# A fused attention and expert kernel: the ranks of the expert routing are made on GpSimd instead of VectorE

## The chip, the cores and the metric

The kernel runs on the 8 cores of one Trainium2 chip. Each core has five engines that run their own instruction lists: TensorE (PE), VectorE (DVE), ScalarE (ACT), GpSimd (POOL) and SyncE (SP), which here only issues DMAs. The metric is the device time of the slowest core in microseconds. All cores run the same program on two batches each out of 16, and do not exchange data.

## The reference, cut to what matters

```python
x = x + xattn0(layernorm(x), ctx, ctx)            # stage A: 32 query heads of 8, 8 key heads
x = x + moe(layernorm(x), ...)                    # stage B: 8 experts, top 2, and a shared one
x = x + xattn1(layernorm(x), ctx, Wq, Wkv, Wout)  # stage C: 16 heads of 16, causal
x = x + bitffn(layernorm(x), w1, w2)              # stage D: ternary weights, 8-bit activations

def moe(xf, bias, gate_w, w1, w2, w3, sw1, sw2, sw3):
    scores = sigmoid(xf @ gate_w.T)               # 128 tokens x 8 experts
    _, sel = top_k(scores + bias, 2)              # on a tie the lower index wins
    top = take_along_axis(scores, sel)
    for e in the two chosen:                      # the input is scaled by its score
        r = xf * score_e
        routed += (silu(r @ w1[e].T) * (r @ w3[e].T)) @ w2[e].T
    shared = (silu(xf @ sw1.T) * (xf @ sw3.T)) @ sw2.T
```

## The kernel before

One batch of 128 tokens is a tile: the tokens lie on the 128 partitions. A core holds tiles 0 and 1, and both stay in SBUF from their load to their store. All eight experts are computed for all tokens, and the weight of an expert that is not chosen is zero.

The work is cut into parts with names. The letter is the stage: K prepares keys, A is the first attention, B the experts, C the second attention, D the last feed-forward, S and SF turn its weights into ternary ones. A number behind the letter is the step, one behind a point the piece, and the one behind the slash the tile: B3/1 is step B3 of tile 1. Every engine has its own function of that name.

The order is written out by hand for each engine in the table PROGRAMS; `walk` calls the parts in that order. An engine runs its list strictly in order and waits at semaphores. In TensorE's list the number behind @ is the PSUM bank that a part writes; `fill` waits until the former user of that bank is done with it. FILL puts idle matmuls (L301, of ones) ahead of some parts of TensorE, after that wait.

Parts that matter here:

- K1 turns the context keys of both tiles (TensorE L425) and is copied to KA. K2 multiplies context and WkvT for one tile (L434); ScalarE reads it three times (L686 to L688), VectorE once (L1005), and GpSimd's K3 finishes the key stack, which TensorE turns in K3.0 and K3.1 (L439).
- A1h, A1l and A1 build and turn the query stack of the first attention. A2.0 to A2.3 are scores and, on VectorE, their row maxima (L1100); GpSimd splits each maximum in two bf16 numbers (A2, L855 and L856); A3 turns the queries again with them, and is copied out; A4 is the exponential on ScalarE (L710); A5 multiplies by the values and is copied out; A6 turns back, divides and adds to x.
- A0, B0, C0 and D0 are layer norm statistics on VectorE and, under the same name, a root on GpSimd. B0n and C0n normalise on VectorE (L943).
- B1 turns the normed input. B2 on TensorE makes the gate logits and the shared expert (L514), B3 and B4 four experts each (L514, 128x512 float32). On ScalarE B2 is exp and tanh, B3 and B4 tanh scaled by half the score. On VectorE B2 is the routing, B2s, B3 and B4 gate the products (L1141) and multiply by the weight route_c (L1157). B5 turns the result (L533), B6 multiplies by w2T (L544) and adds to x.
- SA1 and SA2 on GpSimd sum |f1| and |f2| into f_sum (L890, L895); S1.0, S1.1 and S2 are their column sums on TensorE (L404, L409), read by VectorE as scales (L1075). SQ1 and SQ2 subtract the scales on GpSimd (L903, L908), and SF1 and SF2 on VectorE (L1087) make the ternary weights that D2 and D4 need. K3, C1 to C10 of the second attention follow the pattern of A.

The routing on VectorE, eleven instructions on 8 or 64 numbers for each token, is this. `other` and `own` are the biased scores spread to 8x8; `before` is 1 where the other expert has the lower index, and is made once by GpSimd's Z2:

```python
chain(v.tensor_tensor(gt[u][:], other, own, ALU.is_gt), wait=False)
chain(v.tensor_tensor(eq[u][:], other, own, ALU.is_equal))
chain(v.tensor_tensor(eq[u][:], eq[u][:], before[:], ALU.mult))
chain(v.tensor_tensor(gt[u][:], gt[u][:], eq[u][:], ALU.add))
chain(v.tensor_reduce(r["rank"], gt[u][:], FREE, ALU.add))
```

An expert is chosen where its rank is under 1.5. `chain` waits after each instruction for its end.

Of the kernel before, what the change touches and what calls it, by code (L numbers as in the profile page):

```python
# [31 lines left out]
P = 128  # L32
# [59 lines left out]
        K2/1@7 K1/0@4 A1.0/0@0 A1.1/0@6 A2.0/0@4 A1.0/1@7 A2.1/0@0 A1.1/1@6 A3.0/0@2 A2.2/0@4 A4.0/0@0 A2.0/1@6 A2.3/0@2  # L92
        A3.1/0@4 A3.2/0@5 A4.1/0@2 A2.1/1@0 A3.3/0@4 A2.2/1@6 A4.2/0@2 A3.0/1@5 A4.3/0@0 A5.0/0@4 A2.3/1@6 A4.0/1@2
        A5.1/0@0 A3.1/1@5 A6.0/0@1 A3.2/1@6 A4.1/1@2 A3.3/1@4 A6.1/0@5 A4.2/1@6 A4.3/1@0 K2/0@4 A5.0/1@3 A5.1/1@2 B1/0@0
        A6.0/1@7 A6.1/1@5 B2/0@0 B3/0@2 B4/0@4 S1.0/0@0 B5.0/0@7 B5.1/0@2 B1/1@6 S1.1/0@3 B2/1@6 B3/1@0 B5.2/0@4
        B6.0/0@3 B6.1/0 B4/1@6 B5.0/1@0 B5.1/1@2 K3.0/0@5 C1/0@4 B6.0/1@0 B5.2/1@2 C2/0@6 K3.1/0@7 B6.1/1 C3.0/0@2
        S2/0@6 C3.1/0@7 K3.0/1@1 C4.0/0@4 C1/1@7 C4.1/0@2 C2/1@7 C5.0/0@0 K3.1/1@6 C5.1/0@5 C3.0/1@3 C6.0/0@0 C3.1/1@6
        C4.0/1@2 C6.1/0@4 C4.1/1@6 C7.0/0@0 C7.1/0 C5.0/1@1 C8/0@0 C5.1/1@4 C6.0/1@2 C9/0@7 C6.1/1@0 C10/0@7 C7.0/1@5
        C7.1/1 C8/1@2 C9/1@2 C10/1@5 D1/0@4 D2.0/0@6 D2.1/0@1 D1/1@4 D2.0/1@1 D2.1/1@2 D3.0/0@3 D3.1/0@7 D4/0@2 D3.0/1@6
        D3.1/1@1 D4/1@5  # L100
# [16 lines left out]
        B5.2/1 C2/0 B6/1 C0/1 C0n/1 S2/0 C4.0/0 C4.1/0 C2/1 C5.1/0 C3.0/1 C3.1/1 SF2.0/0 C4.0/1 C4.1/1 C5.0/1 C8/0
        SF1.3/0 C9/0 SF2.1/0 C10/0 D0/0 SF2.2/0 C8/1 D0m/0 SF2.3/0 D0n/0 C10/1 D0/1 D0m/1 D2.0/0 D2.1/0 D0n/1 D2c.0/0
        D2c.1/0 D2.0/1 D2d.0/0 D2.1/1 D2d.1/0 D2c.0/1 D2c.1/1 D2d.0/1 D2d.1/1 D4/0 D3.1/1 D4/1
# [1170 lines left out]
```

## Time and profile before

| | us |
|---|---|
| median of 3 runs | 101.25 (101.09 to 101.26) |
| the profiled execution | 100.89 |
| its span on the slowest core | 99.1 (cores 98.0 to 99.1) |
| TensorE busy | 86.9 (88%) |
| VectorE busy | 79.5 (80%) |
| ScalarE busy | 56.7 (57%) |
| GpSimd busy | 37.9 (38%) |

The span runs from the first to the last instruction of a core; the profiled time is that of the launch. The stages overlap: A lies between 5 and 31 us, B between 28 and 60, C between 53 and 83, D from 78 on. TensorE's busy time includes 38 idle matmuls, 12.2 us, of which 16 stand at the start. The page puts 66% of the chain that ended last on TensorE, 22% on VectorE and 4% on ScalarE. From 19 us to 64.6 us that chain has only TensorE instructions. The granted clock of TensorE is 1.00 in every window of 10 us but the last.

### The profile page before, as it was taken

The page shows a single profiled execution, that of the slowest core. Times are in us where ns is not written, and L with a number is a line of the kernel's source. Part 1 is how long each engine was busy: PE and PEld are TensorE (multiplying, and loading weights), DVE is VectorE, ACT ScalarE, POOL GpSimd, SP SyncE. Part 2 cuts the span into 40 slices and gives each one's busy share as a digit, 9 for nine tenths or more (in the row PEclk, how much of TensorE's full clock was granted, in tenths as well). Part 3 has the DMA queues.
Part 4 walks back from the last instruction along what each step waited for, and adds up shares of the span by engine and source line. Part 5 has one row for each costly group of instructions (what it writes and reads, how often), then busy time and mean ns, then how long its engine had stood idle before and what let it go on. Part 6 is the DMA issues. An engine that isn't in the chain of part 4 may idle for free.

```text
span 99.1 us, 1912 instructions; the slowest of 8 cores (98.0 to 99.1 us)
## 1 busy us (share of the span) xinstructions
PE 86.9 (88%) x670; PEld 52.5 (53%) x670; DVE 79.5 (80%) x194; ACT 56.7 (57%) x92; POOL 37.9 (38%) x86
## 2 busy tenths in 40 slices
...
GB/s 62 120 127 168 261 179 277 300 274 241 218 197 265 30 0 3 0 0 0 3 0 0 0 7 0 0 7 0 0 0 0 7 3 0 0 0 0 0 53 53
DMA packets 7945, 7.08 MB, mean 71 GB/s; under 512 B 960, under 2 KB 7872, under 8 KB 7936
## 3 DMA queue, kind: packets, MB, share of 16 engines
...
## 4 chain that ended last, share of the span: by engine, by line
PE 66%; DVE 22%; issue 5%; ACT 4%; POOL 1%; POOLq 0%; DVEq 0%
PE pair L514 16%; PE pair L544 8%; PE pair L301 6%; DVE neg_maxA L1100 6%; PE pair L495 4%; PE pair L439 3%; PE pair L570 3%; PE pair L566 3%; DVE qscale L1212 3%; PE pair L618 2%; PE pair L600 2%; PE pair L533 2%; PE pair L502 2%; PE pair L434 2%; PE pair L484 2%
## 5 line engine op out<-in xcount | busy, mean ns | idle before, releaser
L301 PE MATMUL pair<-onesb 128*128 128x512 bf16 x38 | 12.2, 461 | 2.9 <-POOL identb L811 2.1
L710 ACT ACTIVATE PA<-pair 128x1024 f32<-128x1024 f32 x12 | 12.0, 1024 | 2.7 <-PE pair L570 2.1
L1100 DVE TENSOR_REDUCE neg_maxA<-pair 128x8 f32<-128x1024 f32 x8 | 9.3, 1218 | 0.4 <-PE pair L465 0.4
L733 ACT ACTIVATE tB<-pair,route_half 128x128 f32<-128x128 f32 x16 | 4.6, 368 | 8.3 <-PE pair L514 7.4
L301 PEld LDWEIGHTS pair<-onesb 128*128 128x128 bf16 x38 | 4.1, 115 | 8.3 <-issue 5.6
L544 PE MATMUL pair<-w2T,PA 128*128 128x256 f32 x36 | 8.3, 381 | 0.0
L514 PE MATMUL pair<-w1T,xTB 128*128 128x512 f32 x16 | 7.6, 599 | 0.0
L514 PE MATMUL pair<-w3T,xTB 128*128 128x512 f32 x16 | 7.5, 592 | 0.0
L544 PEld LDWEIGHTS pair<-w2T,PA 128*128 128x128 f32 x36 | 6.6, 190 | 0.8
L673 ACT ACTIVATE QA<-pair 128x1024 bf16<-128x1024 bf16 (+1 forms) x8 | 6.3, 813 | 1.0 <-PE pair L452 0.5
L903 POOL TENSOR_TENSOR f<-f,f_scales 128x512 f32<-128x512 f32 x4 | 5.4, 1379 | 1.2 <-DVE f_scales L1075 1.2
L908 POOL TENSOR_TENSOR f<-f,f_scales 128x512 f32<-128x512 f32 x4 | 5.4, 1379 | 0.9 <-DVE f_scales L1075 0.9
L855 POOL CAST query_stackA<-neg_maxA 128x8 bf16<-128x8 f32 x8 | 1.7, 218 | 10.2 <-DVE neg_maxA L1100 10.2
L439 PE MATMUL pair<-identb,query_stackC 128*98 128x128 bf16 x64 | 5.0, 221 | 0.4 <-DVE query_stackC L991 0.3
L673 ACT ACTIVATE OA<-pair 128x512 f32<-128x512 f32 x6 | 3.6, 599 | 2.9 <-PE pair L600 2.2
L1105 DVE TENSOR_REDUCE neg_maxC<-pair 128x8 f32<-128x1024 f32 x4 | 4.9, 1223 | 0.3 <-PE pair L570 0.2
L514 PEld LDWEIGHTS pair<-w3T,xTB 128*128 128x128 f32 x16 | 3.0, 190 | 3.8 <-issue 3.8
L439 PEld LDWEIGHTS pair<-identb,query_stackC 128*98 128x98 bf16 x64 | 4.2, 124 | 1.5 <-issue 0.5
L784 ACT ACTIVATE PA<-PA 128x512 f32<-128x512 f32 x4 | 2.5, 632 | 3.8 <-DVE PA L1205 3.8
L673 ACT ACTIVATE query_stackA<-pair 98x1024 bf16<-98x1024 bf16 x4 | 4.0, 1020 | 1.3 <-PE pair L439 1.3
L1157 DVE SCALAR_TENSOR_TENSOR tB<-pair,route_c,tB 128x128 f32<-128x128 f32 x16 | 4.5, 345 | 0.1
L890 POOL TENSOR_TENSOR f_sum<-f 128x1024 f32<-128x1024 f32 x1 | 2.4, 2380 | 5.4 <-ACT f L665 5.4
...
## 6 DMA issues: line engine op xcount, KB each, us to landing
...
```

What stands on the lines that cost most here:

```text
L301: nc.tensor.matmul(self.banks(part)[:, 0:BANK], onesb[:], onesb[:].unsqueeze(1).broadcast_to([P, BANK // P, P]), start=True, stop=True)
L439: last = transpose(bf(ps)[0:KM1, i * P:(i + 1) * P], src[:, h0 + i, :], identb[:])
L514: last = mm(ps[:, o:o + n], xTB[u][:, c, :], w[c], start=(c == 0), stop=(c == DC - 1))
L544: last = mm(ps[:, 0:D], hTB[u][:, e, :], w_2[:, e, :], start=(e == E), stop=(e == E - 1))
L673: op(dst, src, ACT.Copy).then_inc(S[name][s.tile], 1)
L710: op(dst[:, 8 * j:8 * (j + 1), :], ps[:].rearrange("p (h t) -> p h t", t=P), ACT.Exp, scale=scale).then_inc(S[name][s.tile], 1)
L733: ins = op(tB[u][:, (e0 + i) * HID:(e0 + i + 1) * HID], ps[:, i * HID:(i + 1) * HID], ACT.Tanh, scale=rt["half"][u][:, e0 + i:e0 + i + 1])
L903: g.tensor_tensor(w, w, f1s[:, j % 2 * BANK:(j % 2 + 1) * BANK], ALU.subtract).then_inc(S["f1_over"][0], 1)
L908: g.tensor_tensor(w, w, f2s[:].unsqueeze(1).broadcast_to([P, BANK // D, D]), ALU.subtract).then_inc(S["f2_over"][0], 1)
L1100: v.tensor_reduce(nm, ps[:].rearrange("p (h t) -> p h t", t=P), FREE, ALU.max, negate=True).then_inc(S["maxA"][u], 1)
L1105: v.tensor_reduce(nm, ps[:].rearrange("p (h t) -> p h t", t=P), FREE, ALU.max, negate=True).then_inc(S["maxC"][u], 1)
L1157: ins = v.scalar_tensor_tensor(out=hB[u][:, sl], in0=ps[:, BANK + i * HID:BANK + (i + 1) * HID], scalar=rt["c"][u][:, e0 + i:e0 + i + 1], ...
```

## The change

VectorE's B2 keeps the score, half the score, the biased score and the two comparisons. These now go into the two halves of one tile, `above` (8 x 16), in place of `gt` and `eq`. A new part R on GpSimd does the rest for each tile: the product of score and half score, the tie-break product, a tree of four sums that folds 16 columns to one, the comparison with 1.5 and the weights. VectorE's B3 and B4 wait for the third count of the semaphore `score`, which R gives. VectorE no longer waits for `before_set`.

With it the four tables of PROGRAMS and FILL are written anew, over all stages.

```diff
-        gt = each("gt", [P, E, E])
-        eq = each("eq", [P, E, E])
+        above = each("above", [P, E, 2 * E])
...
+            def R(s, u):
+                r = {n: t[u][:] for n, t in rt.items()}
+                eq = above[u][:, :, E:2 * E]
+                s.wait("score")
+                chain(g.tensor_tensor(r["sel"], r["score"], r["half"], ALU.mult))
+                s.wait("score", 2)
+                chain(g.tensor_tensor(eq, eq, before[:], ALU.mult))
+                n = E
+                while n:
+                    t = above[u][:, :, 0:n]
+                    chain(g.tensor_tensor(t, t, above[u][:, :, n:2 * n], ALU.add))
+                    n //= 2
+                chain(g.tensor_scalar(r["rank"], above[u][:, :, 0], 1.5, None, ALU.is_lt))
+                g.tensor_tensor(r["c"], r["rank"], r["sel"], ALU.mult).then_inc(S["score"][u], 1)
...
-                dve.wait_ge(once["before_set"], 1)
...
-                chain(v.tensor_tensor(gt[u][:], other, own, ALU.is_gt), wait=False)
-                chain(v.tensor_tensor(eq[u][:], other, own, ALU.is_equal))
-                chain(v.tensor_tensor(eq[u][:], eq[u][:], before[:], ALU.mult))
-                chain(v.tensor_tensor(gt[u][:], gt[u][:], eq[u][:], ALU.add))
-                chain(v.tensor_reduce(r["rank"], gt[u][:], FREE, ALU.add))
-                chain(v.scalar_tensor_tensor(out=r["sel"], in0=r["rank"], scalar=1.5, in1=r["score"], op0=ALU.is_lt, op1=ALU.mult))
-                s.wait("score")
-                chain(v.tensor_tensor(r["c"], r["sel"], r["half"], ALU.mult))
+                chain(v.tensor_tensor(above[u][:, :, E:2 * E], other, own, ALU.is_equal), wait=False)
+                v.tensor_tensor(above[u][:, :, 0:E], other, own, ALU.is_gt).then_inc(S["score"][u], 1)
...
+                s.wait("score", 3)
...
-        Z0/0 A0/0 A0/1 A2.0/0 A2.1/0 KV/0 A2.2/0 A2.3/0 A2.0/1 A2.1/1 Z1/0 A2.2/1 A2.3/1 B0/0 Z2/0 SA1/0 B0/1 K3/1 K3/0
+        Z0/0 A0/0 Z1/0 Z2/0 A0/1 A2.0/0 A2.1/0 A2.2/0 KV/0 K3/0 A2.3/0 A2.0/1 A2.1/1 K3/1 A2.2/1 A2.3/1 B0/0 B0/1 R/0
+        SA1/0 R/1 C0/0 SQ1.0/0 SQ1.1/0 SA2/0 SQ1.2/0 SQ2.0/0 C0/1 C4.0/0 SQ1.3/0 C4.1/0 C4.0/1 C4.1/1 SQ2.1/0 SQ2.2/0
```

Three places show what the new order does. Names in these rows end in the number of the tile or of the pair of banks, and x8 is eight instructions alike.

ScalarE after the query stack of tile 0 (query_stackA_0), before:

```order
L673 ACTIVATE query_stackA_0<-xnA_0 128x32x16
L686 ACTIVATE key_stackC_1<-pair3 128x16x2x16
L687 ACTIVATE key_stackC_1<-pair3 128x16x16
L688 ACTIVATE VC_1<-pair3 128x16x16
L673 ACTIVATE query_stackA_1<-xnA_1 128x32x8
L673 ACTIVATE query_stackA_1<-xnA_1 128x32x16
L673 ACTIVATE QA_0<-pair0 128x1024
L673 ACTIVATE QA_0<-pair3 128x1024
L673 ACTIVATE QA_1<-pair3 128x1024 x2
L710 ACTIVATE PA_0<-pair0 128x1024
```

and now:

```order
L672 ACTIVATE query_stackA_0<-xnA_0 128x32x16
L672 ACTIVATE KA<-pair1 128x1024
L685 ACTIVATE key_stackC_1<-pair3 128x16x2x16
L686 ACTIVATE key_stackC_1<-pair3 128x16x16
L687 ACTIVATE VC_1<-pair3 128x16x16
L672 ACTIVATE query_stackA_1<-xnA_1 128x32x8
L672 ACTIVATE query_stackA_1<-xnA_1 128x32x16
L685 ACTIVATE key_stackC_0<-pair0 128x16x2x16
L686 ACTIVATE key_stackC_0<-pair0 128x16x16
L687 ACTIVATE VC_0<-pair0 128x16x16
L672 ACTIVATE QA_0<-pair2 128x1024
```

The copy of K1 to KA has come to ScalarE, and the three reads of K2 for tile 0 (key_stackC_0 twice, VC_0), which before stood behind the last copies of the attention, stand ahead of the first copy of tile 0's turned queries to QA_0; the copy of A1.0/0 has gone to VectorE.

GpSimd behind layer norm B of tile 0, before; SA1 is the sum from f1:

```order
L890 TENSOR_TENSOR f_sum<-f1 128x1024
L872 TENSOR_TENSOR varB_1<-mean_varB_1,eps 128x1
L873 TENSOR_TENSOR rstdB_1<-varB_1,minus_half 128x1
L848 CAST key_stackC_1<-key_restC_1 128x16x2x16
L850 TENSOR_TENSOR key_stackC_1<-key_restC_1,key_stackC_1 128x16x16
L848 CAST key_stackC_0<-key_restC_0 128x16x2x16
L850 TENSOR_TENSOR key_stackC_0<-key_restC_0,key_stackC_0 128x16x16
```

and now:

```order
L871 TENSOR_TENSOR varB_1<-mean_varB_1,eps 128x1
L872 TENSOR_TENSOR rstdB_1<-varB_1,minus_half 128x1
L891 TENSOR_TENSOR route_sel_0<-route_score_0,route_half_0 128x8
L893 TENSOR_TENSOR above_0<-above_0,before 128x8x8
L897 TENSOR_TENSOR above_0<-above_0 128x8x8
L897 TENSOR_TENSOR above_0<-above_0 128x8x4
L897 TENSOR_TENSOR above_0<-above_0 128x8x2
L897 TENSOR_TENSOR above_0<-above_0 128x8
L899 TENSOR_SCALAR route_rank_0<-above_0 128x8
L900 TENSOR_TENSOR route_c_0<-route_rank_0,route_sel_0 128x8
L905 TENSOR_TENSOR f_sum<-f1 128x1024
L891 TENSOR_TENSOR route_sel_1<-route_score_1,route_half_1 128x8
```

The root of tile 1's layer norm B (varB_1, rstdB_1) now stands ahead of the sum, and tile 0's eight routing instructions between the two; K3's stacks have moved to the first attention.

TensorE in the second attention up to the product with the values of tile 0 (C7.0/0, L600). C5.1/0 and C3.0/1 turn query_stackC_0 and query_stackC_1 with the identity; C6.0/0 is the product of query_stackA_0 and KC_0 behind its mask. Before:

```order
L439 MATMUL pair2<-identb,query_stackC_0 98x128 x8
L439 MATMUL pair1<-identb,query_stackC_1 98x128 x8
L566 MATMUL pair0<-maskT,identb 128x512 x2
L570 MATMUL pair0<-query_stackA_0,KC_0 128x128 x8
L439 MATMUL pair3<-identb,query_stackC_1 98x128 x8
L566 MATMUL pair1<-mask,identb 128x512 x2
L570 MATMUL pair1<-KC_1,query_stackA_1 128x128 x8
L566 MATMUL pair2<-maskT,identb 128x512 x2
L570 MATMUL pair2<-query_stackA_0,KC_0 128x128 x8
L566 MATMUL pair3<-mask,identb 128x512 x2
L570 MATMUL pair3<-KC_1,query_stackA_1 128x128 x8
L600 MATMUL pair0<-PA_0,VC_0 32x128 x16
```

and now:

```order
L565 MATMUL pair2<-maskT,identb 128x512 x2
L569 MATMUL pair2<-query_stackA_0,KC_0 128x128 x8
L438 MATMUL pair3<-identb,query_stackC_0 98x128 x8
L438 MATMUL pair0<-identb,query_stackC_1 98x128 x8
L438 MATMUL pair1<-identb,query_stackC_1 98x128 x8
L565 MATMUL pair2<-maskT,identb 128x512 x2
L569 MATMUL pair2<-query_stackA_0,KC_0 128x128 x8
L565 MATMUL pair0<-mask,identb 128x512 x2
L569 MATMUL pair0<-KC_1,query_stackA_1 128x128 x8
L565 MATMUL pair1<-mask,identb 128x512 x2
L569 MATMUL pair1<-KC_1,query_stackA_1 128x128 x8
L599 MATMUL pair2<-PA_0,VC_0 32x128 x16
```

C6.0/0 stood behind C5.1/0 and C3.0/1 and now stands ahead of both; the two turns of tile 1's queries, C3.0/1 and C3.1/1, follow each other.

## Rows read from the trace of the kernel before

**Rows 1.** The page: the span.

```profile
span 99.1 us, 1912 instructions; the slowest of 8 cores (98.0 to 99.1 us)
```

**Rows 2.** Busy time by windows: window, length, then busy PE, PEld, DVE, ACT, POOL.

```profile
20.00:30.00 10.00, 10.00 (x85) 4.47 (x85) 7.17 (x17) 8.96 (x14) 3.98 (x18) 1.00 0.87 233
...
50.00:60.00 10.00, 10.00 (x65) 7.63 (x64) 8.14 (x21) 3.72 (x8) 6.35 (x6) 1.00 0.01 2
```

**Rows 3.** Timeline, start and first attention: start, length, instruction, [idle before <-releaser].

```profile
9.19 0.60 ACT L686 ACTIVATE key_stackC<-pair 128x512 bf16<-128x512 f32 x1 [3.12 <-PE pair L434]
...
10.21 0.95 ACT L673 ACTIVATE query_stackA<-xnA 128x256 bf16<-128x256 f32 x2
...
12.71 2.36 DVE L1100 TENSOR_REDUCE neg_maxA<-pair 128x8 f32<-128x1024 f32 x2
...
13.51 1.94 ACT L673 ACTIVATE QA<-pair 128x1024 bf16<-128x1024 bf16 x2 [0.52 <-PE pair L452]
...
16.03 1.02 ACT L710 ACTIVATE PA<-pair 128x1024 f32<-128x1024 f32 x1 [0.58 <-PE pair L484]
...
24.01 0.60 ACT L673 ACTIVATE QA<-pair 128x512 bf16<-128x512 bf16 x1 [0.37 <-PE pair L475]
...
24.50 2.88 ACT L710 ACTIVATE PA<-pair 128x1024 f32<-128x1024 f32 x3
```

**Rows 4.** Timeline, TensorE, expert stage.

```profile
29.86 0.63 PE L514 MATMUL pair<-sw1T_gateT,xTB 128*128 128x136 f32 x4
...
37.63 1.02 PE L404 MATMUL pair<-f_sum,ones 128*128 128x512 f32 x2
...
48.95 1.98 PE L514 MATMUL pair<-w1T,xTB 128*128 128x512 f32 x4
```

**Rows 5.** Chain that ended last: start, length, what.

```profile
44.62 0.44 PE pair L533 x4
...
53.19 0.45 PE pair L439 x8
53.64 0.22 PE pair L417 x2
...
61.47 0.44 PE pair L566 x2
```

**Rows 6.** Timeline, TensorE, second attention.

```profile
62.29 0.41 PE L417 MATMUL pair<-ident,xnC 128*128 128x128 f32 x2
...
66.48 0.65 PE L439 MATMUL pair<-identb,query_stackC 128*98 128x128 bf16 x8 [0.27 <-DVE query_stackC L991]
...
71.03 1.08 PE L600 MATMUL pair<-PA,VC 128*32 128x128 f32 x32
...
77.45 0.75 PE L600 MATMUL pair<-PA,VC 128*32 128x128 f32 x20
```

**Rows 7.** Timeline, VectorE, routing of tile 0.

```profile
33.13 0.22 DVE L1130 TENSOR_TENSOR eq<-route_v 128x64 f32<-128x64 f32 x1
...
33.38 0.23 DVE L1131 TENSOR_TENSOR eq<-eq,before 128x64 f32<-128x64 f32 x1
...
34.35 0.17 DVE L1136 TENSOR_TENSOR route_c<-route_sel,route_half 128x8 f32<-128x8 f32 x1
```

**Rows 8.** Timeline, GpSimd: small operations, the long sum, the power.

```profile
14.00 0.22 POOL L855 CAST query_stackA<-neg_maxA 128x8 bf16<-128x8 f32 x1 [5.91 <-DVE neg_maxA L1100]
14.30 0.23 POOL L856 TENSOR_TENSOR query_stackA<-neg_maxA,query_stackA 128x8 bf16<-128x8 f32 x1
...
34.37 2.38 POOL L890 TENSOR_TENSOR f_sum<-f 128x1024 f32<-128x1024 f32 x1 [5.44 <-ACT f L665]
...
79.38 0.55 POOL L881 TENSOR_TENSOR qscale<-varD,plus_half 128x1 f32<-128x1 f32 x1
```

**Rows 9.** Timeline, GpSimd's passes over f and a VectorE instruction beside them.

```profile
41.35 4.18 POOL L903 TENSOR_TENSOR f<-f,f_scales 128x512 f32<-128x512 f32 x3 [1.20 <-DVE f_scales L1075]
...
44.33 1.23 DVE L1121 TENSOR_SCALAR route_den<-gate_exp 128x8 f32<-128x8 f32 x1
```

More of the change, by code:

```diff
@@ L91 @@
     "tensor": """
[L92 to L100, printed above, removed]
+        K1/0@2 K2/1@7 A1.0/0@2 K2/0@1 A1.1/0@5 A2.0/0@6 A2.1/0@2 A1.0/1@0 A1.1/1@5 A2.2/0@6 A3.0/0@4 A2.0/1@2 A3.1/0@5
@@ L101 @@
+        C3.1/1@2 C6.1/0@4 C4.0/1@0 C4.1/1@2 C7.0/0@4 C7.1/0 C5.0/1@5 C8/0@0 C5.1/1@3 C6.0/1@4 C9/0@2 C6.1/1@6 C10/0@3
+        C7.0/1@1 C7.1/1 C8/1@6 C9/1@1 C10/1@7 D1/0@2 D2.0/0@7 D2.1/0@4 D1/1@6 D2.0/1@1 D2.1/1@5 D3.0/0@2 D3.1/0@7 D4/0@3
+        D3.0/1@1 D3.1/1@7 D4/1@5
         """,
     "scalar": """
-        A1h/0 K2/1 A1h/1 A1.0/0 A1.1/0 A1.0/1 A1.1/1 A4.0/0 A3.1/0 A3.2/0 A4.1/0 A3.3/0 A4.2/0 A4.3/0 A5.0/0 A4.0/1
-        A5.1/0 A3.2/1 A4.1/1 A4.2/1 A4.3/1 A5.0/1 A5.1/1 K2/0 S1.0/0 B2/0 S1.1/0 B3/0 B4/0 S2.0/0 B2/1 S2.1/0 B5.2/0
@@ L105 @@
-        B3/1 B4/1 C2/0 K3.0/0 K3.1/0 C3.0/0 C3.1/0 K3.0/1 C1/1 C2/1 C5.0/0 K3.1/1 C6.0/0 C6.1/0 C7/0 C5.1/1 C6.0/1
-        C6.1/1 C7/1 C9/1 G/0 D1/0 D2.0/0 D2.1/0 D1/1 D2.0/1 D2.1/1 D3.0/0 D3.1/0 D3.0/1
+        A1h/0 K1/0 K2/1 A1h/1 K2/0 A1.1/0 A1.0/1 A1.1/1 A3.0/0 A3.1/0 A4.0/0 A4.1/0 A4.2/0 A5.0/0 A3.0/1 A4.3/0 A3.1/1
+        A4.0/1 A3.2/1 A4.1/1 A4.2/1 A4.3/1 A5.0/1 A5.1/1 B1/0 S1.0/0 B2/0 S1.1/0 B3/0 S2.0/0 B4/0 B2/1 B5.1/0 S2.1/0
+        B5.2/0 B3/1 B4/1 C2/0 B5.2/1 K3.1/0 C3.1/0 K3.0/1 C1/1 C5.0/0 C2/1 C6.0/0 C3.0/1 K3.1/1 C6.1/0 C7/0 C5.0/1
```

25 lines of the change are left out of this document (15 added, 10 removed).

## The prediction

> **What bounds the kernel now.** I read the page first: the slowest core spans 99.1 us [rows 1], and the profiled execution took 100.89 us, so 1.8 us lie around the span. Busy time by windows comes next: TensorE is busy 10.00 of 10 us in each of the four windows from 20 to 60 us, the first and last of which are shown, while VectorE has 7.17 and 8.14 there [rows 2]. That is the stretch in which the routing lies. The chain that ended last runs on TensorE from 19 to 64.6 us, then hops between TensorE, ScalarE and VectorE. So there are three regimes: an attention start that fills ScalarE, an expert stage bound by TensorE's amount of work, and a latency-bound end. An instruction taken off VectorE in the middle regime shortens nothing by itself. What counts is when that regime starts, how much TensorE work it holds, and how tightly the end is ordered.
>
> **The routing itself.** Per tile VectorE loses five instructions, from the tie-break product at 33.38 to the weights that end at 34.52: 1.14 us, 2.3 for both tiles [rows 7]. None of it lies on the chain, since TensorE works through it; value 0. A gain would need a waiting TensorE, a loss is priced next. GpSimd gets eight instructions per tile: one product of scores, the tie-break, four sums, a comparison, a product. Small GpSimd operations follow each other every 0.30 us (14.00 to 14.30), and the dearest small one there is, the power, takes 0.55 [rows 8]; the trace has none of this 8x8x8 shape. The first of the eight starts while VectorE still compares, so seven steps stand behind the comparisons: 2.1 us at 0.30, 3.9 at 0.55. I take 0.32 (nearest are the small ones; the two 64-wide ones read more), 2.25 us against 1.17 on VectorE.
>
> Who waits for that? In tile 0 the comparisons ended at 33.35 [rows 7]; I expect 33.45. The weights are then there at 35.7. They are wanted by VectorE's product of B3/0, after TensorE's 3.43 us of B3, ScalarE's tanh and a gating pass, about 36.65: 0.9 us of slack. Queued behind R/0 on GpSimd is SA1, one sum of 2.38 us [rows 8], so f_sum comes at 38.1. TensorE wants it for S1.0/0: before, that stood 7.77 us behind B2/0 (29.86 to 37.63) [rows 4]; now B1/1, B2/1, B5.0/0 and B5.1/0 are ahead of it too (0.22 + 0.91 + 0.11 + 0.44), so about 39.7. Slack 1.6 us. Tile 1's R/1 stands behind SA1 and ends near 43, far ahead of its use. Term: 0, from 0 up to the second rival.
>
> **The rewritten order, first attention.** ScalarE's list now has the K1 copy and all reads of K2/0 ahead of the first exponential. Prices: two 1024-column copies 1.94, so 0.97 each; the reads of a K2 1.02 (9.19 to 10.21); a 512-column copy 0.60; the last three exponentials 2.88, so 0.96 each [rows 3]. Up to the last exponential of tile 1 it gains 0.97 + 1.02 and one 512-column copy, and gives up one 1024-column and one 512-column copy: net +1.02 us. The work before sums to 1.02 + 0.95 + 4x0.97 + 6x0.60 + 8x0.96 = 17.1; from 9.19 that ends at 26.3, and the last exponential really ended at 27.38, so 1.0 us was idle (gaps of 0.52, 0.58 and 0.37 are shown, some of them overlapped) [rows 3]. Now K1/0 runs first on TensorE and ScalarE starts 0.45 us earlier, at 8.75, with 18.2 us of work: 26.9 without any gap, 27.9 with the same gaps. I take 27.8, a shift of +0.4, because K2/0's reads fill the 0.52 gap but A1.0/0 must now wait for the K1 copy in its bank. Ends: -0.5 (no gap) and +1.0 (all of the extra work shows). The first maximum on VectorE stays within 0.1 us of 12.71 [rows 3], as the KA copy leaves VectorE but A1h/1 comes later. This shift passes whole into the start of the expert stage, B2/0: 29.86 becomes 30.25.
>
> **Expert stage.** From B2/0 to B4/1 TensorE takes 19.09 us (29.86 to 48.95) without a gap [rows 2, 4]. The same parts stand between them, and C1/0 and B5.0/1 are new there: 0.22 and a quarter of 0.44 [rows 5]. So 19.42, and B4/1 starts at 49.67. I looked for stalls inside: B5.2/0 needs VectorE's B4/0, which now waits behind B5.0/0 and B2/1 and ends near 42.7, where TensorE arrives at 42.7. It fits exactly, and costs up to 0.4 if it does not.
>
> From B4/1 to C1/1 was 13.34 us (48.95 to 62.29) [rows 4, 6]. K3.0/0, C1/0 and B5.0/1 have left (0.45 + 0.22 + 0.11), and C4.1/0 has come in: 0.44 for its mask and 0.45 for its eight products [rows 5]. That is 13.45, so 63.1; but VectorE now takes the maxima of C4.0/0 (1.18 us, half of 2.36 [rows 3]) ahead of normalising xnC/1, and GpSimd has SQ2.0 ahead of its root. By that line C1/1 is at 63.3, **+1.0**.
>
> **Second attention, where it comes back.** C2/1 no longer waits behind C4.1/0 (0.9 us) after C1/1, so the query stack of tile 1 is complete 3.75 us after C1/1 instead of 4.14: C3.0/1 at 67.1 against 66.48, +0.6. There TensorE stood idle (0.27, released by VectorE [rows 6]); C6.0/0 now fills that wait. Before, six parts filled the stretch from C3.0/1 to C7.0/0, 66.48 to 71.03 [rows 6]; C6.0/0, 0.44 + 0.45, has left it, so C7.0/0 starts at 70.75, **-0.3**. After that the turned maxima of C5.1/1 are copied by VectorE, beside ScalarE's C5.0/1, where ScalarE did both; a further 0.25 off up to C7.0/1: 76.9 for 77.45 [rows 6]. **-0.55.**
>
> **The end.** The order from C8/1 on is nearly the same. Four fills more (three before C9/1, one before D1/1) stand in waits that are longer. The Gelu table is loaded after D1/0 instead of before it, 1.28 us in which tile 0's first product is on VectorE. D3.0/1 and D3.1/1 swap engines at equal length. Value 0 each; if C9/1's fills did not fit, at most 0.65.
>
> **Sum.** +0.40 (start) +0.33 (two parts moved in) +0.27 (to C1/1) -0.38 (C2/1 earlier) -0.92 (C6.0/0 into the wait, rounding) -0.25 (C5.1/1) = -0.55 us. The span goes from 99.1 to 98.55, the profiled time from 100.89 to 100.34, and the median of three from 101.25 to **100.7**. By the ends of the start term, -0.9 to +0.6 further, it is 99.8 to 101.3.
>
> **Rivals.**
>
> *Attention slips whole.* ScalarE was idle only 1.0 us in 18, and each of those gaps was a handover that the new order does not remove. Then the extra 1.02 us shows and is not caught up, since TensorE has no gap until 64. Time 100.7 + 0.6 = 101.3, no change. For it: every bank of the new order has a former user to wait for. Against it: K2/0's reads can fill a gap.
>
> *GpSimd is slow at the ranks, and SA1 behind them is late.* The place is S1.0/0 on TensorE, which waits in order for f_sum. With p us a step, f_sum is there at 33.45 + 7p + 2.38; TensorE wants it at 39.7, so it decides from p = 0.55, the price of the power [rows 8], and the kernel ends slower than before from p = 0.63. At 0.8 the stall is 1.7 us: **102.4**. For it: strided 8x8x8 reads are in no row. Against it: the 128x8 ones cost 0.22.
>
> *Port.* route_den, of the form that takes 0.17 in tile 0, took 1.23 us at 44.33 and ended with the third of GpSimd's passes at 45.5 [rows 9]: VectorE waited for the pass in hand. C0n/0 is such an instruction, and now stands right behind S1.1, whose end also releases SQ1.0 (1.39 us a pass [rows 9]). If the pass wins, xnC/0 is at 49.9 instead of 48.8, TensorE wants it at 49.45 and stalls 0.5 to 0.6: 101.25, no change. The Trainium skill, SBUF — State Buffer, section "Who interferes with whom", says that the pair of ports shared by VectorE and GpSimd is an exclusive lock which the first to issue keeps for its whole instruction; by that rule moving work to GpSimd can cost VectorE more than it spares, and the trace agrees in that one row.
>
> *Attention does not slip and the second attention packs better.* ScalarE near its gapless 26.9: 100.7 - 0.9 = **99.8 to 100.3**. For it: the second attention of before has ordered waits that I removed only where I could see them.
>
> **Chances.** Forecast (100.3 to 101.0) 0.40; better packing 0.15; attention slips 0.20 (101.05 to 101.6); slow ranks 0.13 (101.6 to 102.6); port 0.07; something in no list 0.05, on the slow side. A measurement of this kernel can tell about 0.2% from no change, 0.2 us. Faster: 0.40 + 0.15 = 0.55. Within 0.2%: 0.13 of the attention case and 0.07 of the port, 0.20. Slower: 0.07 + 0.13 + 0.05 = 0.25. The range 99.7 to 101.9 holds the first two cases, the slipping attention, the port and the nearer part of slow ranks, and leaves about 0.2 out.
>
> **What would show it.** The last exponential of tile 1's first attention at 27.8 and the first L513 matmul at 30.25 (start term); the first matmul of B4/1 at 49.7 without a TensorE gap since; eight GpSimd steps 0.3 apart and no wait at S1.0/0; C1/1 at 63.3, C7.0/0 at 70.75, C7.0/1 at 76.9. I am wrong if TensorE shows gaps between 30 and 60 us, if the ranks take over 4 us, or if C7.0/1 comes later than 77.4.

## The result

The kernel after takes **100.69 us** (median of 6 runs, 100.38 to 100.79), the kernel before 101.08 in the same rounds (6 runs, 100.88 to 101.26): a ratio of 0.9955, with a 95% interval of 0.9933 to 0.9977. That is 0.45% faster, small but larger than the 0.2% that can be told from nothing. 100.7 was forecast, from 101.25 before. Some of that agreement is luck: the forecast gain was 0.55 us, and the measured one is 0.39 between the medians and 0.45 by the ratio, since the kernel before was itself 0.17 faster here than in the runs that the forecast started from.

The profiled execution took 100.74 us. The page, against [rows 1] and the busy sums of before (VectorE 79.5 us, GpSimd 37.9):

```profile
span 99.0 us, 1921 instructions; the slowest of 8 cores (98.0 to 99.0 us)
...
PE 87.8 (89%) x671; PEld 53.4 (54%) x672; DVE 74.5 (75%) x182; ACT 57.5 (58%) x94; POOL 41.9 (42%) x102
```

Five us have left VectorE, four have come to GpSimd, and the span is 0.1 us shorter. Neither number explains the other.

Busy time by windows, core 0, which answers to [rows 2]:

```profile
20.00:30.00 10.00, 9.76 (x97) 4.73 (x94) 7.60 (x17) 8.40 (x13) 3.69 (x13) 1.00 0.92 266
...
50.00:60.00 10.00, 10.00 (x56) 7.42 (x55) 7.87 (x19) 4.49 (x12) 7.04 (x6) 1.00 0.01 2
```

TensorE is still full or nearly so from 20 to 60 us, so only the stretches around that can give or take time.

**A clock to read by.** Absolute times of two executions can't be compared to 0.1 us here. In both kernels sixteen fills precede TensorE's first real matmul (of K2/1 before, of K1/0 after), which then starts between 7.10 and 8.13 us before and between 7.46 and 8.49 after, depending on the core. Timelines of TensorE after, core 7 and core 0 (start, length, instruction):

```profile
2.13 5.50 PE L300 MATMUL pair<-onesb 128*128 128x512 bf16 x16 [2.13 <-POOL identb L810]
7.46 0.61 PE L424 MATMUL pair<-identb,key_stackA 128*128 128x128 bf16 x8
```

```profile
2.13 6.52 PE L300 MATMUL pair<-onesb 128*128 128x512 bf16 x16 [2.13 <-POOL identb L810]
8.49 0.61 PE L424 MATMUL pair<-identb,key_stackA 128*128 128x128 bf16 x8
```

Counted from that first real matmul the eight cores agree within 0.1 us all the way to the end. (In a few executions below half of the chip was granted a lower clock for a while; of those the other cores are read.) The medians over the cores, in us from it:

| first matmul of | before | after | shift | forecast shift |
|---|---|---|---|---|
| B2/0, the expert stage | 21.73 | 21.90 | +0.17 | +0.40 |
| B4/1 | 40.83 | 41.22 | +0.39 | +0.73 |
| C1/1 | 54.17 | 54.93 | +0.76 | +1.00 |
| C7.0/0 | 62.88 | 62.77 | -0.11 | -0.30 |
| C7.0/1 | 69.31 | 68.68 | -0.63 | -0.55 |
| end of C10/1's addition | 75.14 | 74.67 | -0.47 | -0.55 |
| end of the last addition | 88.80 | 88.34 | **-0.46** | -0.55 |

The shape is the forecast one: late by the middle, early at the end. The same places on TensorE in absolute time, core 0, for [rows 4] and [rows 6]:

```profile
30.37 0.63 PE L513 MATMUL pair<-sw1T_gateT,xTB 128*128 128x136 f32 x4
...
39.82 1.02 PE L403 MATMUL pair<-f_sum,ones 128*128 128x512 f32 x2
...
49.69 1.88 PE L513 MATMUL pair<-w1T,xTB 128*128 128x512 f32 x4
...
63.40 0.41 PE L416 MATMUL pair<-ident,xnC 128*128 128x128 f32 x2 [0.36 <-DVE xnC L958]
...
71.25 1.08 PE L599 MATMUL pair<-PA,VC 128*32 128x128 f32 x32
...
77.15 1.08 PE L599 MATMUL pair<-PA,VC 128*32 128x128 f32 x32
```

The ranks of tile 0 on GpSimd, which answer to [rows 7] and [rows 8]:

```profile
33.23 0.20 POOL L891 TENSOR_TENSOR route_sel<-route_score,route_half 128x8 f32<-128x8 f32 x1
33.51 0.45 POOL L893 TENSOR_TENSOR above<-above,before 128x64 f32<-128x64 f32 x1
34.03 1.23 POOL L897 TENSOR_TENSOR above<-above 128x64 f32<-128x64 f32 x4
...
35.69 0.20 POOL L900 TENSOR_TENSOR route_c<-route_rank,route_sel 128x8 f32<-128x8 f32 x1
35.85 2.38 POOL L905 TENSOR_TENSOR f_sum<-f 128x1024 f32<-128x1024 f32 x1
```

The weights are there at 35.89, 2.38 us after the product of L893 began: seven steps, 0.34 apart. VectorE wants them at 36.81, and f_sum (38.23) is wanted at 39.82.

In the end two VectorE instructions (SF2.1 and SF2.2) take 2.34 us, against 0.68 for one by itself, beside three passes of GpSimd. Core 0:

```profile
75.76 2.34 DVE L1102 SCALAR_TENSOR_TENSOR f2q<-f,f2q 128x512 bf16<-128x512 f32 x2
78.03 0.41 DVE L1187 TENSOR_TENSOR x<-pair,x 128x256 f32<-128x256 f32 x1
...
79.88 0.25 DVE L1181 RECIPROCAL rlC<-pair 128x16 f32<-128x16 f32 x1
```

```profile
73.22 3.73 POOL L923 TENSOR_TENSOR f<-f,f_scales 128x512 f32<-128x512 f32 x3
```

L1181 is C8/1; TensorE had ended the matmuls that it reads at 79.61.

### The profile page after: what moved, and what is told of

Same layout as the page of the kernel before. It is cut to its first block, busy times and chain, and to the rows that moved or that the text cites. A ratio compares the mean times of both kernels' runs of the same rounds, so it can differ in the third digit from the quotient of the medians.

```text
span 99.0 us, 1921 instructions; the slowest of 8 cores (98.0 to 99.0 us)
## 1 busy us (share of the span) xinstructions
PE 87.8 (89%) x671; PEld 53.4 (54%) x672; DVE 74.5 (75%) x182; ACT 57.5 (58%) x94; POOL 41.9 (42%) x102
## 4 chain that ended last, share of the span: by engine, by line
PE 58%; DVE 29%; issue 5%; POOL 4%; ACT 2%; POOLq 0%; DVEq 0%
PE pair L513 16%; PE pair L543 8%; PE pair L300 7%; PE pair L494 4%; DVE neg_maxA L1115 4%; PE pair L438 4%; DVE neg_maxC L1120 3%; DVE qscale L1220 3%; POOL f L923 2%; DVE f2q L1102 2%; PE pair L555 2%; PE pair L532 2%; DVE PA L1213 2%; PE pair L403 2%; PE pair L416 2%
## 5 line engine op out<-in xcount | busy, mean ns | idle before, releaser
L300 PE MATMUL pair<-onesb 128*128 128x512 bf16 x40 | 13.0, 467 | 2.4 <-POOL identb L810 2.1
L672 ACT ACTIVATE QA<-pair 128x512 bf16<-128x512 bf16 (+1 forms) x8 | 5.8, 763 | 0.8 <-PE pair L474 0.8
L1148 DVE SCALAR_TENSOR_TENSOR tB<-tB,pair 128x512 f32<-128x512 f32 (+1 forms) x6 | 3.3, 549 | 2.6 <-ACT tB L732 2.5
L672 ACT ACTIVATE OA<-pair 128x512 f32<-128x512 f32 x5 | 3.0, 597 | 3.4 <-PE pair L599 2.4
L854 POOL CAST query_stackC<-neg_maxC 128x8 bf16<-128x8 f32 x4 | 1.5, 365 | 7.0 <-DVE neg_maxC L1120 7.0
```

The costliest lines, as they stand in the source:

```text
L300: nc.tensor.matmul(self.banks(part)[:, 0:BANK], onesb[:], onesb[:].unsqueeze(1).broadcast_to([P, BANK // P, P]), start=True, stop=True)
L672: op(dst, src, ACT.Copy).then_inc(S[name][s.tile], 1)
```

## The experiments

The theory: the ranks on GpSimd cost nothing in the new order and are what lets it work; the loss up to C1/1 is work moved ahead of it, and the gain comes from C6.0/0 in TensorE's wait. The rivals: the order gains and the ranks are indifferent; the gain lies elsewhere in the second attention; or the difference is only where the clock put the start. The last is settled by the table: counted from the start, each of the eight cores ends 0.4 to 0.5 us earlier than any did before. Places below are in us from each core's first real matmul, as in the table.

**The order alone.** The tables after, with R taken out of GpSimd's and its work back in VectorE's B2, as before.

```diff
-        ... B0/0 B0/1 R/0 SA1/0 R/1 C0/0 ...
+        ... B0/0 B0/1 SA1/0 C0/0 ...
```

> The new order of all engines, with the ranks back on VectorE inside B2. My theory: the ranks are worth nothing where they stood before, but the new order puts VectorE's B2/1 ahead of its B4/0, so that tile 1's ranks (1.14 us) now delay tile 0's last expert product. In the changed kernel that product ends at 42.6 us and TensorE's B5.2/0 wants it at 42.8; 1.14 us more makes TensorE wait about 0.9 us, and nothing absorbs a gap there. So 0.9 us slower than the changed kernel, 101.5, and about 0.4 slower than before. The rival (only the order brings the gain, the place of the ranks does not matter): the changed kernel's time, 100.7. A second rival (VectorE is short of time everywhere): more than 2.3 us slower than the changed kernel.

Ratio 1.0475 (1.0425 to 1.0524): 5.6 us slower than the kernel after by its places (end 93.90), all of it between B2/0 and B4/1 on every core, where 0.9 was expected. VectorE, GpSimd and TensorE, core 0:

```profile
33.16 2.36 DVE L1150 SCALAR_TENSOR_TENSOR route_sel<-route_rank,route_score 128x8 f32<-128x8 f32 x1
...
35.75 0.41 DVE L958 TENSOR_SCALAR xnB<-x,mean_varB,rstdB 128x256 f32<-128x256 f32 x1
...
33.15 2.35 POOL L905 TENSOR_TENSOR f_sum<-f 128x1024 f32<-128x1024 f32 x1 [0.86 <-ACT f L664]
...
36.31 0.41 PE L416 MATMUL pair<-ident,xnB 128*128 128x128 f32 x2 [2.41 <-DVE xnB L958]
36.56 3.40 PE L513 MATMUL pair<-w1T,xTB 128*128 128x512 f32 x4
39.76 2.10 PE L513 MATMUL pair<-w3T,xTB 128*128 128x512 f32 x4
...
47.42 0.63 PE L532 MATMUL pair<-ident,tB 128*128 128x128 f32 x4 [1.10 <-DVE tB L1172]
```

Three things in a row. SA1 began 0.01 us before route_sel, which then took 2.36 us for its usual 0.17, as long as SA1. xnB of tile 1 stood behind it, and TensorE idled for 2.41 us. Then its clock fell to the lower level (a granted clock of 0.50 in each microsecond from 37 to 40), and four matmuls that take 1.88 took 3.40. Against the kernel after: B1/1 2.57 later, then 1.73 for the slow matmuls, then 1.26 before B5.2/0; together 5.56.

**The order alone, with SA1 held.** As above, and SA1 waits until VectorE's weights are there.

```diff
+                s.wait("score", 2)
                 g.tensor_tensor(f_sum[:], f1[:, 0, :], f1[:, 1, :], ALU.add)
```

> The order of the kernel after with the ranks back on VectorE, as in the first run, but GpSimd's sum of 2.35 us (SA1) starts only once VectorE's weights are done, so that no pass of GpSimd stands beside route_sel. Theory (the 5.6 us of the first run were 1 us of VectorE time without slack, plus a lock of 2.4 us that let TensorE go idle and its clock fall): 0.9 to 1.3 us slower than the kernel after, ratio to before 1.004 to 1.009, no gap of TensorE before B1/1, route_sel 0.2 us long. Rival (the new order cannot do without GpSimd's ranks, whoever runs beside them): 4 to 5.5 us slower than the kernel after, ratio 1.035 to 1.05.

Ratio 1.0097 (1.0067 to 1.0127). B4/1 at 42.65, +1.44 on the kernel after, the end at 89.76, +1.43, a little more than expected. TensorE and VectorE, core 4 (its B2/0 is at 30.32):

```profile
34.09 0.17 DVE L1151 SCALAR_TENSOR_TENSOR route_sel<-route_rank,route_score 128x8 f32<-128x8 f32 x1
...
34.94 0.41 PE L416 MATMUL pair<-ident,xnB 128*128 128x128 f32 x2
...
44.22 0.63 PE L532 MATMUL pair<-ident,tB 128*128 128x128 f32 x4 [0.97 <-DVE tB L1174]
```

It parts the causes: 1.43 us is what VectorE's own ranks cost in the new order (about 0.3 at B1/1, behind xnB/1; about 1.1 at B5.2/0, behind the product of B4/0), and 4.1 of the 5.6 us were the stretched route_sel and the clock. With VectorE's ranks the order before is the better one, by 1%; the new order needs GpSimd's.

**The ranks alone, in the order before.** R/0 behind Z2/0 and R/1 behind SQ1.2/0 on GpSimd.

```diff
-        ... B0/0 Z2/0 SA1/0 B0/1 ... SQ1.2/0 C0/0 ...
+        ... B0/0 Z2/0 R/0 SA1/0 B0/1 ... SQ1.2/0 R/1 C0/0 ...
```

> The old order of all engines, with the ranks on GpSimd: R/0 stands ahead of SA1, R/1 behind SQ1.2. My theory: VectorE's 2.3 us bring nothing, since TensorE has no gap there. GpSimd's sum SA1 comes at least 1.2 us later, with f_sum at 38.1 us where TensorE wants it at 37.6, and behind it the root of tile 1's layer norm comes late by the same and holds up B1/1. So 0.5 us slower than before (0.3 to 0.8), 101.6. The rival (VectorE's relief is the gain): 0.2 to 0.5 us faster than before. No effect at all would be 101.1.

Ratio 1.0034 (1.0012 to 1.0056), against before. On cores 0 to 2 B4/1 is at 41.41, 0.59 later than before, and the end at 89.28, 0.49 later, as expected. TensorE on core 0:

```profile
37.12 1.10 PE L403 MATMUL pair<-f_sum,ones 128*128 128x512 f32 x2 [0.45 <-POOL f_sum L905]
```

By itself the move is a loss: in the order before, S1.0/0 comes 1.7 us earlier after B2/0 and waits for the sum that stands behind the ranks.

**The ranks made slower.** Eight idle 8x8x8 products more in R/0 of the kernel after.

```diff
+                for _ in range(8 if u == 0 else 0):
+                    chain(g.tensor_tensor(idle[:], above[u][:, :, E:2 * E], before[:], ALU.mult))
                 chain(g.tensor_scalar(r["rank"], above[u][:, :, 0], 1.5, None, ALU.is_lt))
```

> The changed kernel with eight more 8x8x8 products in R of tile 0, written to a tile nobody reads: a dose of 2.6 to 2.9 us on GpSimd between the comparisons and the weights. In the changed kernel the weights end at 35.9 us, are wanted at 36.8 and hold back f_sum, which comes at 38.2 and is wanted at 39.8. My theory: the first slack is 0.9 us, the second 1.6; with 2.8 us more TensorE waits about 1.2 us at S1.0, and at most 0.3 more for the expert product: 1.2 to 1.5 us slower than the changed kernel. The rival (slack is larger, or TensorE catches up later): under 0.5 us. With no slack at all: 2.8 us.

Cores 0 to 3 of the profiled execution: B4/1 and the end both 1.8 later (42.98 to 43.02, and 90.09 to 90.15). Core 0:

```profile
35.31 3.12 POOL L901 TENSOR_TENSOR idle_sum<-above,before 128x64 f32<-128x64 f32 x8
...
40.36 0.76 PE L533 MATMUL pair<-ident,tB 128*128 128x128 f32 x5 [0.95 <-DVE tB L1168]
41.52 1.10 PE L404 MATMUL pair<-f_sum,ones 128*128 128x512 f32 x2 [0.40 <-POOL f_sum L908]
```

The weights and f_sum are 3.2 us late, and TensorE 1.8. Both waits of the forecast are there, the product first and then f_sum, which had 1.6 us of slack and decides. The loss is more than the 1.2 to 1.5 expected because the dose was: the expectation took 0.33 for a product, and they were 0.39 apart.

**C6.0/0 out of the wait, on TensorE alone.**

```diff
-        ... K3.1/1@6 C6.0/0@4 C5.1/0@7 C3.0/1@1 ...
+        ... K3.1/1@6 C5.1/0@7 C3.0/1@1 C6.0/0@4 ...
```

> The changed kernel with one part moved: TensorE's C6.0/0 stands behind C3.0/1 again, as before. My theory: C6.0/0 fills TensorE's wait for the query stack of tile 1, and moving it out costs its length, 0.88 us, of which the wait of before (0.3 to 0.4 us, now filled) is the part that it had to itself: 0.5 to 0.9 us slower than the changed kernel up to C7.0/0 and to the end. The rival (the second attention is bound by ScalarE's copies, or by VectorE's maxima, and not by TensorE's order): under 0.2 us.

There is one execution. On its cores 0 to 3 C1/1 is as in the kernel after (54.94), C7.0/0 at 64.58 and the end at 90.14: 1.8 later, at least twice what was expected. ScalarE's list still had the exponential ahead of C3.0/1's copy, so both copies waited. Core 0:

```profile
69.03 1.02 ACT L709 ACTIVATE PA<-pair 128x1024 f32<-128x1024 f32 x1 [2.41 <-PE pair L569]
69.94 1.02 ACT L672 ACTIVATE query_stackA<-pair 98x1024 bf16<-98x1024 bf16 x1
70.85 1.03 ACT L672 ACTIVATE KC<-pair 98x1024 bf16<-98x1024 bf16 x1
```

**The same on both engines.** ScalarE's order is K3.1/1, C3.0/1, C6.0/0.

```diff
-        ... C2/1 C6.0/0 C3.0/1 K3.1/1 C6.1/0 ...
+        ... C2/1 K3.1/1 C3.0/1 C6.0/0 C6.1/0 ...
```

> C6.0/0 behind C3.0/1 on TensorE, and on ScalarE too (K3.1/1, C3.0/1, C6.0/0 there), as the kernel before had it. The run before moved it on TensorE alone and lost 1.8 us. Theory (most of that was ScalarE waiting in order for C6.0/0 with C3.0/1's copy behind it; the exponential C6.1/0 is bound by three ScalarE passes in a row, 68.1 to 71.1): C1/1 unchanged, C7.0/0 0.2 to 0.5 us later than in the kernel after, the end 0.2 to 0.5 later. Rival (the term of the prediction, TensorE's wait filled by 0.9 us of work): C7.0/0 and the end 0.9 later.

Ratio 1.0121 (1.0078 to 1.0163); C7.0/0 at 64.35, +1.58, and the end 1.72 later. Both expectations were too small. TensorE, core 4:

```profile
67.33 0.65 PE L438 MATMUL pair<-identb,query_stackC 128*98 128x128 bf16 x8 [0.91 <-DVE query_stackC L1006]
...
70.00 0.60 PE L565 MATMUL pair<-maskT,identb 128*128 128x512 bf16 x2 [0.70 <-ACT PA L709]
```

The wait of 0.91 is empty again, and a second one has come: C6.0/0 and C6.1/0 share bank 4, so C6.1/0 can only begin once ScalarE has read C6.0/0 (0.70). 0.91 + 0.70 = 1.61. C6.0/0 in the early wait fills it and has its bank read by the time C6.1/0 wants it; in this order that is worth 1.6 us, not its own 0.89. This doesn't say that the change gained 1.6 there, since the order before used other banks and copied C3.0/1 on VectorE.

**Another order of that chain.** VectorE copies C3.0/1, TensorE does C4.0/1 ahead of C6.1/0, C5.0/1 ahead of C7.0/0 and C6.0/1 ahead of C5.1/1. Some banks, ScalarE's order and two of GpSimd's passes are moved with it, as the expectation lists, so the result belongs to all of that together.

```diff
-        C6.1/0@4 C4.0/1@0 C4.1/1@2 C7.0/0@4 C7.1/0 C5.0/1@5 C8/0@0 C5.1/1@3 C6.0/1@4 C9/0@2 C6.1/1@6 C10/0@3
+        C4.0/1@0 C6.1/0@4 C4.1/1@2 C5.0/1@5 C7.0/0@4 C7.1/0 C6.0/1@6 C5.1/1@3 C8/0@0 C6.1/1@4 C9/0@2 C10/0@3
```

> The second attention's chain of tile 1 in another order. C3.0/1 is copied by VectorE (0.68 us) in place of ScalarE (1.02); TensorE does C4.0/1 ahead of C6.1/0 and C5.0/1 ahead of C7.0/0; ScalarE copies C5.0/1 ahead of OA of tile 0; C6.0/1 and C6.1/1 exchange banks. SQ2.1 and SQ2.2 on GpSimd run early, and SF1.3, SF2.0, SF2.2 lie in idle places of VectorE, as in the run with early passes. Theory (what sets C7.0/1 is the chain C3.0/1, its copy, C4.0/1, maxima, C5.0/1, its copy, C6.0/1, exponentials, in which ScalarE's copies and TensorE's C6.1/0 stand in the way by 0.34 + 0.5): C1/1 as in the kernel after, C7.0/0 later by 0.5 to 1.0, C7.0/1 and the end 0.5 to 0.8 earlier than in the kernel after, ratio to before 0.987 to 0.991. Rival (tile 0's part is the one that sets the end: its C7.0/0 is late and C8/0, C9/0, C10/0 slip): C7.0/1 within 0.2 of the kernel after or later, end 0 to 0.5 later.

Ratio 1.0120 (1.0102 to 1.0138): C7.0/1 at 70.68, 2.0 later, the end at 90.11, 1.8 later. A miss. The first of tile 1's two exponentials did start 0.22 us earlier than in the kernel after (66.48 for 66.70), but the second waited, and so did TensorE. ScalarE and TensorE of core 2:

```profile
74.92 1.02 ACT L709 ACTIVATE PA<-pair 128x1024 f32<-128x1024 f32 x1 [0.61 <-PE pair L569]
77.28 1.02 ACT L709 ACTIVATE PA<-pair 128x1024 f32<-128x1024 f32 x1 [1.34 <-PE pair L569]
```

```profile
76.21 0.59 PE L565 MATMUL pair<-maskT,identb 128*128 128x512 bf16 x2 [0.43 <-DVE query_stackA L1027]
...
78.08 1.10 PE L617 MATMUL pair<-WoutT,oTC 128*128 128x256 f32 x4 [0.61 <-DVE oTC L1027]
```

C5.1/1 now stood behind C6.0/1 on TensorE, so C6.1/1 had to wait for its copy (76.21), and C10/0 for VectorE's copy of C9/0 (78.08). C7.0/1 reads only the first exponential, but stands behind both in TensorE's list. In the kernel after TensorE has neither wait, and the two exponentials run without a gap (75.19, 2.17 for both). Shortening the way to the first alone gained nothing.

**GpSimd's passes early.** SQ2.1 to SQ2.3 in GpSimd's idle time from VectorE's C2/1 on; SF1.3, SF2.0 and SF2.2 in idle places of VectorE.

```diff
-        ... SQ1.3/0 C4.1/0 C4.0/1 C4.1/1 SQ2.1/0 SQ2.2/0 SQ2.3/0 D0/0 ...
+        ... SQ1.3/0 C4.1/0 SQ2.1/0 SQ2.2/0 SQ2.3/0 C4.0/1 C4.1/1 D0/0 ...
```

> GpSimd's three passes SQ2.1 to SQ2.3 moved from behind C4.1/1 (73.2 to 76.9) into its idle time, from the end of VectorE's C2/1 (67.3) on; VectorE's SF1.3, SF2.0 and SF2.2 moved to idle places behind C4.1/1, C9/0 and D0n/0. Theory (the pair f2q of 2.34 us beside GpSimd's passes delays C10/0 and through it VectorE's C8/1): up to C7.0/1 unchanged within 0.15, both f2q about 0.69 each, C10/0's add on VectorE near 77.3 instead of 78.03, C8/1 0.2 to 0.3 earlier, end 0.2 to 0.5 us earlier than the kernel after. Rival (VectorE's place in the end has slack, the end hangs on TensorE and ScalarE): end within 0.1. Other rival (passes of GpSimd beside the copies and maxima of 67 to 71 us lengthen these): C7.0/1 and end 0.3 to 1 later.

Ratio 0.9943 (0.9923 to 0.9962); the interval overlaps that of the kernel after. By the places it is told more finely: C7.0/1 at 68.75, +0.07, the end at 88.19, **-0.14**, on all cores. VectorE, core 0:

```profile
75.17 1.28 DVE L1104 SCALAR_TENSOR_TENSOR f2q<-f,f2q 128x512 bf16<-128x512 f32 x2
76.62 0.42 DVE L1189 TENSOR_TENSOR x<-pair,x 128x256 f32<-128x256 f32 x1 [0.18 <-PE pair L617]
```

The pair takes 1.28 for 2.34, and from C7.0/1 to C10/1's addition there are 5.77 us in place of 5.99 (before: 5.83). So the 0.16 that the kernel after gave back in the end was VectorE beside those passes. Three parts of VectorE's list moved in the same edit; what ties the gain to the passes is the pair's own length.

**Fewer fills at the start.** Three kernels, the one after with other fills.

```diff
-    K1/0:16 A1.0/1:2 ...
+    K1/0:12 A1.0/1:2 ...                                       (12 fills)
+    K1/0:12 A1.0/1:3 A3.1/0:1 A3.2/0:1 A4.2/0:1 ...            (12, spread)
+    K1/0:14 A1.0/1:2 A3.1/0:1 A3.2/0:1 A4.2/0:1 ...            (14, spread)
```

> 12 fills ahead of K1/0 instead of 16, nothing else. In both kernels every core is alike once its first real matmul has run, and that one starts when the fills end, 7.46 to 8.49 by core. Theory (the fills set the slowest core's start, the key stack is ready at 6.5 and the query stack at 8.3): first real matmul of the slowest core at 7.7 or earlier, all cores within 0.5, time 0.5 to 0.8 us shorter than the kernel after. Rival (TensorE then runs the attention start at its lower clock for longer, or the stacks are what counts): time unchanged within 0.2, or up to 0.5 longer.

> Again 12 fills ahead of K1/0 in place of 16, and four fills put into short waits of TensorE between 11 and 17 us (one more before A1.0/1, one each before A3.1/0, A3.2/0, A4.2/0). The run with 12 alone had its cores start between 6.64 and 7.20, and five of eight then lost 0.3 to 1.3 us when the granted clock fell near 17 us. Theory (the clock fell because TensorE did too little in that stretch; the four fills hold it): all cores start before 7.3, B2/0 21.9 to 22.0 after the start on all of them, time 1.0 to 1.3 us shorter than the kernel after, ratio to before 0.982 to 0.987. Rival (the clock falls all the same, as these fills are short or take the place of work): five cores lose 1.3 again, time within 0.3 of the kernel after. A cost of up to 0.2 is possible if a fill stands in the way of a step.

> 14 fills ahead of K1/0 and three fills in the waits before A3.1/0, A3.2/0 and A4.2/0. Start of the slowest core near 7.6, between 7.2 (12 fills) and 8.49 (16). Theory: no core loses its clock, time 0.5 to 0.8 us shorter than the kernel after, ratio to before 0.987 to 0.991. Rival (clock falls near 17 us on some cores): those cores 0.3 to 1.3 later, time that of the kernel after.

| | first real matmul | ratio to before |
|---|---|---|
| after, 16 | 7.46 to 8.49 | 0.9955 (0.9933 to 0.9977) |
| 12 | 6.64 to 7.20 | 0.9968 (0.9948 to 0.9988) |
| 12, spread | 6.62 to 7.20 | **0.9853** (0.9827 to 0.9878) |
| 14, spread | 6.81 to 8.01 | 0.9898 (0.9880 to 0.9916) |

With 12 alone the slowest core starts 1.3 us earlier, and half of the cores of the profiled execution lose just that: end 88.3 on core 0, 89.6 on cores 2, 4, 5 and 7. Timeline of TensorE on core 0 and on core 2, then core 2's windows:

```profile
17.37 1.07 PE L494 MATMUL pair<-PA,VA 128*32 128x512 f32 x8
```

```profile
17.98 1.94 PE L494 MATMUL pair<-PA,VA 128*32 128x512 f32 x8
```

```profile
14.00:16.00 2.00, 1.30 (x17) 1.00 0.95 295
16.00:18.00 2.00, 1.74 (x28) 0.79 0.96 279
18.00:20.00 2.00, 2.00 (x12) 0.50 1.07 349
```

After a stretch with short gaps core 2 was granted the lower level from near 17 us on for a while; core 0, busy for 1.35 of the 2 us from 14 to 16, was not, so what separates the two stays open. It is not an accident of one execution: in each of the 11 at least one core had a granted clock of 0.983 over its span, and 98.7 us or more, where cores at 1.000 had 97.1 to 97.5. With fills in those gaps no core of the profiled executions had the lower level there: ends of 88.3 to 88.8 (12, spread) and of 88.3 to 88.4 (14, spread).

**The version that beats both.** The early passes with 12 fills, spread.

> Two edits that touch different stretches, together: 12 fills ahead of K1/0 with four fills in short waits (1.0 per cent below the kernel after when alone), and the early passes SQ2.1 to SQ2.3 of GpSimd with SF1.3, SF2.0 and SF2.2 in other places (0.14 us between start and end when alone). Theory (the effects add, since the start decides only when everything begins and the passes act behind 73 us): B2/0 21.9 to 22.3 after the start, end 88.2 to 88.6 after it, all cores starting before 7.3; 0.15 us below the run with the fills alone, so near 1.3 us below the kernel after; ratio to before 0.981 to 0.986. Rival (the clock falls on some cores when the passes leave the end, or the early passes collide on another phase of the start): end more than 88.7 on several cores, ratio 0.988 or more.

99.55 us (5 runs, 99.44 to 99.73), ratio to before 0.9841 (0.9827 to 0.9855); ends of 88.13 to 88.59. Against the spread fills alone (0.9853) the ratio tells nothing; the time from B2/0 to the end does, 66.29 us for 66.44 on all eight cores.

## Why the prediction was right, and where not

The sign came out, and the number with some luck. The steps were off by up to 0.4 us and cancelled: the errors below add up to 0.09.

- *ScalarE's extra 1.02 us in the first attention: +0.40.* Missed, +0.17. The gaps took up more than was counted: from the K1 copy at 9.14 to the end of the last exponential at 27.89 ScalarE needed 18.75 us for 18.2 of work, 0.55 idle where 0.85 was assumed. In absolute time the shift of B2/0 looks like +0.51, because the slowest core of one execution started at 8.49 and that of the other at 8.13. The prediction read absolute times and had no term for this, although 1.0 us lies between the cores of one program.
- *Two parts moved into the stretch to B4/1: +0.33.* It was +0.22. No gap, as forecast; B4/0's product ended at 42.68 and B5.2/0 began at 42.84, the fit that the prediction called exact.
- *To C1/1: +0.27.* It was +0.37; TensorE waits 0.36 there for VectorE's xnC.
- *C2/1 earlier and C6.0/0 into the wait: -0.38 - 0.92.* Both missed in size, -0.19 and -0.70; this is the largest error, 0.4 us. From C1/1 to C3.0/1 there are 4.00 us for 4.19. C2/1 no longer stands behind C4.1/0, but C4.1/0 had hidden most of the copy of C1/1, for which C2/1 waits now: it starts 0.98 us after C1/1 for 1.18. C6.0/0 does fill the wait, and from C3.0/1 to C7.0/0 there are 3.85 us for 4.55, where 3.65 were forecast. C4.0/1 waits for ScalarE's copy of C3.0/1, which before was VectorE's, and C4.1/1 for that of K3.1/1, which now stands behind it. Core 0:

```profile
68.09 1.02 ACT L672 ACTIVATE query_stackA<-pair 98x1024 bf16<-98x1024 bf16 x1 [0.22 <-PE pair L438]
69.01 1.02 ACT L672 ACTIVATE KC<-pair 98x1024 bf16<-98x1024 bf16 x1
```

  TensorE begins them at 69.26 and 70.28, about 0.05 and 0.15 later than back to back. What that copy costs was left out of the sum; it was not undone alone, so the share is read, not shown.
- *C5.1/1 shared with VectorE: -0.25.* From C7.0/0 to C7.0/1 it was -0.52. TensorE lost its wait for the copy of C5.1/1, about 0.25 as forecast, and new gaps cost 0.1. The rest is a wait that the prediction did not name: before, C10/0 stood 0.34 us late, since VectorE's copy of C9/0 came behind an SF1.3 of 1.72 us, slow beside GpSimd's passes. The kernel after has SF1.3 earlier (69.14, 0.68 us). This too is read from the traces, not undone alone. Before, core 3:

```profile
74.22 1.72 DVE L1087 SCALAR_TENSOR_TENSOR f1q<-f,f1q 128x512 bf16<-128x512 f32 x1
...
76.41 1.10 PE L618 MATMUL pair<-WoutT,oTC 128*128 128x256 f32 x4 [0.18 <-DVE oTC L1010]
```

- *The end: 0.* Missed, +0.17. The prediction named the waits for fills and the table load, and not SF2.1 and SF2.2 beside SQ2.1 to SQ2.3, which the early passes showed to be the cause.
- *The ranks: 0, with 0.9 and 1.6 us of slack.* Right in the kernel as it is: 0.34 a step for the forecast 0.32, 0.92 and 1.59 of slack. The slowed ranks bear it out: 3.2 late, 1.8 lost. But the prediction gave 0 to what VectorE is spared too, "since TensorE works through it". That holds in the order before, where the ranks alone were a loss. In the new order it is worth 1.43 us: the held sum showed that.
- *Rivals.* Attention did not slip (+0.17 for +1.0). The ranks were far from 0.55 a step. The second attention did not pack better than forecast: from C1/1 to C7.0/1 it gave 1.39 of the 1.55 us. The port at C0n/0 did not come about, VectorE being first by 0.16 us. VectorE and GpSimd, core 0:

```profile
48.43 0.40 DVE L958 TENSOR_SCALAR xnC<-x,mean_varC,rstdC 128x256 f32<-128x256 f32 x1
```

```profile
48.59 2.60 POOL L918 TENSOR_TENSOR f<-f,f_scales 128x512 f32<-128x512 f32 x2 [0.33 <-DVE f_scales L1090]
```

The same rival in another place cost the order alone 2.2 us of VectorE, with SA1 ahead by 0.01 us on all eight cores; in the kernel before route_sel was ahead of SA1 by 0.21 and took 0.17. The Trainium skill, SBUF — State Buffer, section "Who interferes with whom", says that a VectorE instruction with two inputs in SBUF contends with a GpSimd instruction that reads SBUF, and that whoever issues first decides who blocks. These traces agree: route_sel reads two such inputs, and 2.36 us is SA1's whole length.
